# An eight-core Flamingo block: every stage's order written out flat, some weight halves split in one operation

## What was changed

The head, body and tail of each attention layer are replaced by one written-out list per layer, and the lists of all other stages are rewritten. The arithmetic steps are the same; they stand in another order, so the order of the weight tiles differs too (layer 0 uses the value tile first). `HI` and `LO` in capitals split both halves of a tile in one operation if the queue stands at a first half; there are 79 `hi`, 63 `HI`, 63 `lo` and 68 `LO` words, and a word that finds nothing free does nothing. The steps `MASK`, `HOT`, `GATES` and `ROPE` stand elsewhere, and `WARM` words, in all 108 units before, are 96 after, counted by their third field (35 for 24 in the start, 17 for 26 in feed-forward 0, 20 for 25 in feed-forward 1, 0 for 3 in feed-forward 2, 24 for 32 in layer 3).

```diff
--- before.py
+++ after.py
@@ -293,31 +293,36 @@
 
 
 
-START = """LN:a0 WARM:q1:8:9 TURN:a0 hi hi lo WARM:q1:8:10 TURN:ctx SPREAD:a0 WARM:q1:6:11 lo SPREAD:ctx hi GATES hi lo hi"""
-HEAD = ("""lo hi QUERIES:0:0 VALUES:0:0 hi hi lo lo hi VALUES:0:1 lo hi lo KEYS:0:0 hi hi lo lo lo lo KEYS:0:1 QTURN:0:0 hi""",
-        """BLANK QUERIES:1:0 lo lo hi hi QROPE:0 lo QROPE:1 QUERIES:1:1 hi QTURN:1:0""",
-        """lo SPREAD:a2 QUERIES:2:0 VALUES:2:0 VALUES:2:1 hi hi hi lo lo lo hi lo KEYS:2:0 KEYS:2:1 hi hi QTURN:2:0 lo""")
-BODY = ("""lo hi q lo w s o t n v hi hi hi hi x lo lo""",
-        """hi lo q w s lo n o r t hi lo v lo hi hi""",
-        """lo q w hi s lo n o t v hi""")
-TAIL = ("""lo QUERIES:0:7 hi ROPE PTURN:0:5 SCORES:0:6 WO:0:4 lo hi hi SCALE:0:6 QTURN:0:7 lo PV:0:5 PTURN:0:6 hi SCORES:0:7
-    SCALE:0:7 WO:0:5 lo hi lo lo lo hi PV:0:6 lo KEYS:1:0 hi lo PTURN:0:7 hi WO:0:6 lo PV:0:7 hi hi lo lo VALUES:1:0
-    WO:0:7 hi""",
-        """PTURN:1:5 SCORES:1:6 QTURN:1:7 WO:1:4 lo lo SCALE:1:6 hi PV:1:5 hi SCORES:1:7 PTURN:1:6 lo hi WO:1:5 SCALE:1:7 PV:1:6
-    lo lo PTURN:1:7 hi PV:1:7 lo WO:1:6 hi WO:1:7 lo hi hi""",
-        """lo QUERIES:2:3 hi SCORES:2:2 PTURN:2:1 QTURN:2:3 WO:2:0 lo hi SCALE:2:2 lo hi PV:2:1 PTURN:2:2 hi SCORES:2:3 lo lo
-    SCALE:2:3 PV:2:2 WO:2:1 hi lo hi PTURN:2:3 lo WO:2:2 PV:2:3 hi lo WO:2:3 hi hi lo hi""")
-BESIDE = """- - MASK HOT - -"""
-FEED0 = """lo OUT:0 LN:f0 VALUES:1:1 hi KEYS:1:1 hi hi hi lo WARM:p:11:0 QUANT0 lo QTURN0:0 lo QTURN0:1 KROPE:0 lo GATE0 QUANT0I
-    WARM:p:15:1 hi hi KTURN:0 QTURN0:2 hi hi KROPE:1 lo hi DOWN0 KTURN:1 hi LN:a1 TURN:a1 lo hi"""
-FEED1 = """OUT:1 LN:f1 lo WARM:v:11:3 TURN:f1 lo MEAN1 LORA1 hi lo ROUTE1 SCORE1 COEF1 hi hi lo BASE1 hi HTURN1 BASE1LO lo lo hi
-    UP1 hi ADD1 WARM:v:14:4 hi LN:a2 hi lo TURN:a2 lo lo"""
-FEED2 = """CONTEXT3:0 OUT:2 LN:f2 WARM:v:3:25 TURN:f2 CONTEXT3:1 ROUTE2 hi lo BIAS2 BASE2 HTURN2 BASE2LO ADD2 hi CONTEXT3:2
-    CONTEXT3:3 CONTEXT3:4"""
-MIX = """hi LN:a3 hi lo hi hi WARM:v:8:23 FORWARD3:0 FORWARD3:1 INVERSE3:0 lo INVERSE3:1 TOP3:0 WARM:v:20:22 REST3:0 TOP3:1 lo
-    PICK3:0 REST3:1 lo PICK3:1 NORM3:0 WTURN3:0 NORM3:1 MIX3:0 WTURN3:1 RESULT3:0 MIX3:1 lo RESULT3:1 SUM3 WARM:p:4:24"""
-FEED3 = """LN:f3 TURN:f3 lo lo GATE3:0 hi hi lo GATE3:1 lo hi lo HTURN3:0 hi GATE3:2 lo GATE3:3 HTURN3:1 hi hi lo HTURN3:2 lo hi
-    GATE3:4 hi lo hi HTURN3:3 DOWN3:0 lo lo HTURN3:4 GATE3:5 hi DOWN3:1 lo HTURN3:5 DOWN3:2 ADD3"""
+START = """LO LN:a0 WARM:q1:8:9 lo TURN:a0 SPREAD:a0 hi WARM:q1:14:102 TURN:ctx HI WARM:q1:13:103 lo SPREAD:ctx HI LO hi LO hi lo
+    VALUES:0:0 VALUES:0:1 LO hi lo hi lo"""
+LAYER0 = """QUERIES:0:0 QUERIES:0:1 QTURN:0:0 HI hi LO KEYS:0:0 hi hi hi LO KEYS:0:1 QTURN:0:1 hi HI lo QUERIES:0:2 SCORES:0:0 lo
+    QUERIES:0:3 LO hi LO SCORES:0:1 QTURN:0:2 SCALE:0:0 SCALE:0:1 LO QUERIES:0:4 PTURN:0:0 lo hi hi HI hi SCORES:0:2 QTURN:0:3 lo lo
+    LO HI HI HI hi PV:0:0 QUERIES:0:5 PTURN:0:1 hi SCORES:0:3 SCALE:0:2 HI hi HI QTURN:0:4 MASK LO QUERIES:0:6 PV:0:1 PTURN:0:2 HI
+    SCORES:0:4 SCALE:0:3 hi LO QTURN:0:5 lo HI WO:0:0 WO:0:1 PV:0:2 LO lo PTURN:0:3 hi HI SCALE:0:4 SCORES:0:5 WO:0:2 LO PV:0:3
+    PTURN:0:4 lo lo LO HI HOT QTURN:0:6 lo QUERIES:0:7 PV:0:4 HI SCALE:0:5 lo SCORES:0:6 QTURN:0:7 LO SCALE:0:6 HI hi KEYS:1:0 GATES
+    PTURN:0:5 SCORES:0:7 hi LO lo hi SCALE:0:7 WO:0:3 PV:0:5 hi lo HI hi ROPE KROPE:0 PTURN:0:6 LO WO:0:4 HI PV:0:6 PTURN:0:7 lo LO
+    LO WO:0:5 LO LO lo hi lo PV:0:7 HI LO hi lo WO:0:6 hi hi hi lo hi HI HI lo HI HI LO HI HI WO:0:7 OUT:0"""
+FEED0 = """LN:f0 VALUES:1:0 QUANT0 HI KTURN:0 lo lo hi lo HI LO VALUES:1:1 QTURN0:0 QTURN0:1 WARM:p:2:105 GATE0 KEYS:1:1 hi QUANT0I hi
+    KROPE:1 QTURN0:2 lo HI DOWN0 WARM:p:15:104 LO"""
+LAYER1 = """LN:a1 TURN:a1 LO QUERIES:1:0 HI HI KTURN:1 BLANK QROPE:0 LO hi QROPE:1 HI LO hi QUERIES:1:1 HI hi QTURN:1:0 QUERIES:1:2
+    SCORES:1:0 hi QUERIES:1:3 QROPE:2 QTURN:1:1 hi LO HI HI SCALE:1:0 HI lo QUERIES:1:4 QTURN:1:2 HI hi QROPE:3 LO PTURN:1:0
+    SCORES:1:1 SCORES:1:2 HI QUERIES:1:5 QROPE:4 LO HI HI hi SCALE:1:1 QTURN:1:3 QROPE:5 lo SCALE:1:2 HI PV:1:0 QUERIES:1:6 lo
+    QTURN:1:4 PTURN:1:1 QROPE:6 lo hi HI hi SCORES:1:3 LO QTURN:1:5 PV:1:1 WO:1:0 hi HI PTURN:1:2 SCORES:1:4 SCALE:1:3 QUERIES:1:7
+    QTURN:1:6 hi LO QROPE:7 lo HI LO hi PV:1:2 SCALE:1:4 PTURN:1:3 SCORES:1:5 hi SCALE:1:5 WO:1:1 lo PV:1:3 HI lo lo WO:1:2
+    PTURN:1:4 lo HI SCORES:1:6 SCALE:1:6 lo hi PV:1:4 QTURN:1:7 hi PTURN:1:5 HI lo WO:1:3 SCORES:1:7 LO lo lo PV:1:5 PTURN:1:6 hi
+    SCALE:1:7 HI WO:1:4 PV:1:6 PTURN:1:7 hi LO hi WO:1:5 lo PV:1:7 LO lo HI hi LO LO LO LO hi WO:1:6 LO WO:1:7 OUT:1 LO"""
+FEED1 = """LN:f1 TURN:f1 WARM:v:7:106 LO LO LO MEAN1 HI hi LO LORA1 ROUTE1 SCORE1 COEF1 BASE1 HTURN1 BASE1LO lo UP1 HI lo WARM:v:13:107 hi
+    hi ADD1 HI"""
+LAYER2 = """LN:a2 TURN:a2 LO hi SPREAD:a2 hi QUERIES:2:0 HI VALUES:2:0 KEYS:2:0 KEYS:2:1 LO hi LO HI QTURN:2:0 hi VALUES:2:1 hi hi lo
+    QUERIES:2:1 hi LO SCORES:2:0 LO QTURN:2:1 QUERIES:2:2 HI SCALE:2:0 SCORES:2:1 QTURN:2:2 PTURN:2:0 SCALE:2:1 QUERIES:2:3 LO
+    PV:2:0 PTURN:2:1 hi SCORES:2:2 lo QTURN:2:3 lo lo SCALE:2:2 lo PV:2:1 LO hi HI lo WO:2:0 SCORES:2:3 SCALE:2:3 PTURN:2:2 WO:2:1
+    hi LO PV:2:2 PTURN:2:3 lo HI hi LO HI PV:2:3 HI LO lo lo WO:2:2 HI WO:2:3 LO LO hi OUT:2"""
+FEED2 = """LN:f2 TURN:f2 CONTEXT3:0 BIAS2 ROUTE2 BASE2 HI lo BASE2LO HTURN2 ADD2"""
+MIX = """LN:a3 lo LO CONTEXT3:1 CONTEXT3:2 hi CONTEXT3:3 CONTEXT3:4 FORWARD3:0 FORWARD3:1 INVERSE3:0 INVERSE3:1 TOP3:0 REST3:0 LO TOP3:1
+    PICK3:0 WARM:v:15:108 NORM3:0 WTURN3:0 lo LO REST3:1 PICK3:1 NORM3:1 hi MIX3:0 LO lo hi WTURN3:1 RESULT3:0 LO hi MIX3:1
+    RESULT3:1 SUM3"""
+FEED3 = """LN:f3 hi WARM:v:7:110 TURN:f3 LO GATE3:0 HI LO HI LO GATE3:1 hi lo HTURN3:0 lo hi GATE3:2 lo hi GATE3:3 HTURN3:1 lo HTURN3:2 HI
+    hi lo LO hi GATE3:4 LO hi HI HTURN3:3 GATE3:5 DOWN3:0 lo HTURN3:4 DOWN3:1 LO HTURN3:5 WARM:v:1:109 DOWN3:2 ADD3 WARM:p:1:111"""
 
 
 def step_of(word):
@@ -329,35 +334,12 @@
 
 
 def words(text):
-    return [w if w in ("hi", "lo") else step_of(w) for w in text.split()]
-
-
-def attention(lay):
-
-    n, ahead = GROUPS[lay], AHEAD[lay]
-    beside = BESIDE.split()
-    of_group = {"q": ("QUERIES", ahead), "t": ("QTURN", 1), "s": ("SCORES", 0), "n": ("SCALE", 0), "r": ("QROPE", ahead),
-                "w": ("PTURN", -1), "v": ("PV", -1), "o": ("WO", -2)}
-    steps = words(HEAD[lay])
-    for p in range(n - 2):
-        for word in BODY[lay].split():
-            if word in ("hi", "lo"):
-                steps.append(word)
-            elif word == "x":
-                steps += words(beside.pop(0).replace("-", ""))
-            else:
-                kind, distance = of_group[word]
-                if 0 <= p + distance < n:
-                    steps.append((kind, p + distance) if word == "r" else (kind, lay, p + distance))
-    return steps + words(TAIL[lay])
+    return [w if w in ("hi", "lo", "HI", "LO") else step_of(w) for w in text.split()]
 
 
 def plan():
 
-    main = words(START)
-    for lay, feed in enumerate((FEED0, FEED1, FEED2)):
-        main += attention(lay) + words(feed)
-    main += words(MIX) + words(FEED3)
+    main = [step for stage in (START, LAYER0, FEED0, LAYER1, FEED1, LAYER2, FEED2, MIX, FEED3) for step in words(stage)]
 
     tiles, last_use = [], {}
     for step in main:
@@ -369,28 +351,30 @@
     his = [("HI", i, h) for i in range(len(tiles)) for h in range(2)]
     los = [("LO", i, h) for i in range(len(tiles)) for h in range(2)]
 
-    def split(queue, before=None):
+    def split(queue, whole=False, before=None):
 
         while queue and (before is None or queue[0][1] <= before):
             kind, i, h = queue[0]
+            own = [(kind, i, n) for n in range(h, 2 if whole else h + 1)]
             free = i < SPLIT_SLOTS or last_use[tiles[i - SPLIT_SLOTS][0]] in used
-            if kind == "HI" and not free or kind == "LO" and ("HI", i, h) not in used:
+            if kind == "HI" and not free or kind == "LO" and any(("HI",) + w[1:] not in used for w in own):
                 assert before is None
                 return
-            steps.append(queue.pop(0))
-            used.add(steps[-1])
+            steps.append((kind, i, 2) if len(own) == 2 else own[0])
+            del queue[:len(own)]
+            used.update(own)
             if before is None:
                 return
 
     for step in main:
-        if step == "hi":
-            split(his)
-        elif step == "lo":
-            split(los)
+        if step in ("hi", "HI"):
+            split(his, step == "HI")
+        elif step in ("lo", "LO"):
+            split(los, step == "LO")
         else:
             for tile in tiles_of(step):
-                split(his, tiles.index(tile))
-                split(los, tiles.index(tile))
+                split(his, before=tiles.index(tile))
+                split(los, before=tiles.index(tile))
             steps.append(step)
             used.add(step)
     assert not his and not los
@@ -421,6 +405,8 @@
 
```

(8 more changed lines are left out.)

## What the kernel has to compute

```python
x = x + tanh(g_xattn[0]) * L0_xattn(layernorm(x), ctx, Wq, Wk, Wv, Wo)       # 32 heads of 128, 4 KV heads, keys = ctx ++ x
x = x + tanh(g_ffn[0])   * L0_ffn(layernorm(x), ...)                         # dynamic quantisation, 256 inner, SwiGLU
x = x + tanh(g_xattn[1]) * L1_xattn(layernorm(x), ctx, ctx, pos, mask, ...)  # 32 heads, 8 KV heads, rotary, mask
x = x + tanh(g_ffn[1])   * L1_ffn(layernorm(x), W_org, lora_down, lora_up, lora_keys, Wq)  # 8 LoRA experts
x = x + tanh(g_xattn[2]) * L2_xattn(layernorm(x), ctx, Wq, Wk, Wv, Wo)       # 16 heads of 96
x = x + tanh(g_ffn[2])   * L2_ffn(layernorm(x), W_base, b_base, W_router, A, B)            # top-2 router
x = x + tanh(g_xattn[3]) * L3_autocorrelation(layernorm(x), ctx, ctx)        # Fourier correlation, top 8 lags
x = x + tanh(g_ffn[3])   * L3_ffn(layernorm(x), w_gate_up, w_down)           # SwiGLU, 1376 inner
```

## Where the time went without the edit

| | us |
|---|---|
| time, median of 3 runs | 325.09 (324.94 to 338.01) |
| span of the profiled execution, slowest core | 321.9 |
| spans of the 8 cores | 320.3 to 321.9 |
| PE busy | 295.8 (92%) |
| DVE busy | 248.6 (77%) |
| ACT busy | 207.2 (64%) |
| POOL busy | 47.9 (15%) |
| HBM traffic | 68.04 MB, 211 GB/s |

### Profiler output for the unedited kernel

How to read it: one execution, slowest core, us unless ns; L and a number is a source line. 1 busy time by engine, 2 the same in 40 slices (tenths; PEclk the granted TensorE clock), 3 DMA queues, 4 the chain that set the end, 5 groups by cost and what they waited for, 6 DMA issues and landing times.

```text
span 321.9 us, 4725 instructions; the slowest of 8 cores (320.3 to 321.9 us)
## 1 busy us (share of the span) xinstructions
PE 295.8 (92%) x1630; PEld 247.9 (77%) x1630; DVE 248.6 (77%) x411; ACT 207.2 (64%) x435; POOL 47.9 (15%) x47
## 2 busy tenths in 40 slices
PE   4988999999999886989999989899989998998995
PEld 4878888878788774877888878789988765876883
DVE  2488758888799789989999866774687657888892
ACT  1779677888965556555988883353788653842670
POOL 0000111111120124143333310000012112000000
PEclk9999999999999996999999999999999999999999
DMA  5999999998559844568987555366446750320000
GB/s 165 330 324 344 330 347 345 344 333 317 198 171 311 310 166 164 160 233 274 331 287 269 199 186 195 130 204 220 169 148 245 245 198 1 131 100 3 0 0 33
DMA packets 11112, 68.04 MB, mean 211 GB/s; under 512 B 1360, under 2 KB 1744, under 8 KB 4048
## 3 DMA queue, kind: packets, MB, share of 16 engines
q1 hardware_dynamic: 11088, 67.74, 61.7%
HBM read 67.47 MB, written 0.26 MB: 210 GB/s over the span
## 4 chain that ended last, share of the span: by engine, by line
PE 55%; DVE 18%; ACT 10%; DMA 6%; issue 5%; POOL 2%; SPq 2%; ACTq 0%; DVEq 0%; POOLq 0%
PE bank_o L623 17%; PE bank_q L623 11%; DVE split L1217 7%; DMA raw<-in_weights 6%; PE bank_q L605 4%; ACT prob L1087 4%; PE bank_s L623 3%; PE bank_v L779 3%; PE bank_s L758 3%; ACT split L1018 2%; PE bank_p L767 2%; DVE bias L1336 2%; PE bank_v L642 2%; SPq L552 1%; ACT OT L1018 1%
## 5 line engine op out<-in xcount | busy, mean ns | idle before, releaser
L1217 DVE TENSOR_TENSOR split<-raw,split 128x1024 fp32r<-128x1024 f32 (+2 forms) x130 | 149.4, 1179 | 17.1 <-ACT split L1018 16.8
L1018 ACT ACTIVATE split<-raw 128x1024 fp32r<-128x1024 f32 (+2 forms) x130 | 124.1, 1001 | 16.7 <-PE bank_o L623 7.7
L623 PE MATMUL bank_o<-split,OT 128*128 128x512 f32 (+1 forms) x240 | 60.9, 403 | 0.8 <-ACT OT L1018 0.8
L623 PE MATMUL bank_q<-split,zT 128*128 128x512 f32 (+1 forms) x240 | 59.8, 397 | 1.3 <-ACT KT L1018 1.3
L623 PEld LDWEIGHTS bank_q<-split,zT 128*128 128x128 f32 x240 | 44.3, 188 | 10.4 <-ACT KT L1018 1.7
L623 PEld LDWEIGHTS bank_o<-split,OT 128*128 128x128 f32 (+1 forms) x240 | 44.0, 189 | 10.7 <-issue 1.2
L1087 ACT ACTIVATE prob<-bank_s,bias 128x128 f32<-128x128 f32 (+1 forms) x80 | 26.6, 347 | 21.3 <-DVE bias L1336 21.1
L1598 POOL TENSOR_TENSOR prob<-prob,sinv 128x512 f32<-128x512 f32 (+1 forms) x20 | 18.3, 914 | 138.2 <-DVE sinv L1345 138.2
L1582 POOL TENSOR_TENSOR qn<-rotary 128x512 f32<-128x512 f32 x9 | 19.2, 2135 | 24.8 <-DVE rotary L1299 22.6
L779 PE MATMUL bank_v<-PT,V 128*128 128x256 f32 (+1 forms) x80 | 20.7, 381 | 1.3 <-DVE OT L1352 1.1
L758 PE MATMUL bank_s<-KT,QT 128*128 128x128 f32 (+2 forms) x160 | 20.8, 273 | 0.1
(11 more groups left out here) (217 smaller groups left out, 404.6 us busy)
## 6 DMA issues: line engine op xcount, KB each, us to landing
raw<-in_weights SPq DMA_DIRECT2D x54, 1024.0 KB, 7.7
raw<-in_weights SPq DMA_DIRECT2D x7, 768.0 KB, 4.6
inv<-in_ffn SPq DMA_DIRECT2D x1, 1152.0 KB, 24.7
four<-in_fourier SPq DMA_DIRECT2D x1, 832.0 KB, 8.7
rope_sb<-in_rope SPq DMA_DIRECT2D x1, 512.0 KB, 21.4
raw<-in_weights SPq DMA_DIRECT2D x1, 512.0 KB, 4.4
raw<-in_weights SPq DMA_DIRECT2D x1, 384.0 KB, 4.4
route_sb<-in_route SPq DMA_DIRECT2D x1, 324.0 KB, 9.0
```

What stands on the lines that cost most here:

```text
L623: mm = pe.matmul(out, lhs[i][a], rhs[i][b], start=first and i == a == b == 0, stop=last and i == len(lhs) - 1 and (a, b) == passes[2][:2])
L1018: act.activation(dst, src, ACT.Copy, **scaled).then_inc(act_done, one(step, event))
L1217: dve.tensor_tensor(w[:, 1, half(i, h)], raw[i % RAW_SLOTS][:, half(i, h)], f(w[:, 0, half(i, h)]), ALU.subtract).then_inc(dve_done, one(s ...
```

## On the chip

New time over old: 0.9912, so faster.

| | before | after |
|---|---|---|
| time, us | 325.01 (324.25 to 338.01, 4 runs) | 322.11 (322.00 to 322.23, 4 runs) |
| span of the profiled execution, slowest core | 321.9 | 320.2 |
| spans of the 8 cores | 320.3 to 321.9 | 316.7 to 320.2 |
| PE / DVE / ACT / POOL busy | 295.8 / 248.6 / 207.2 / 47.9 | 295.4 / 246.1 / 205.3 / 65.8 |

The ratio is 0.9912, with a 95% interval of 0.9885 to 0.9938: faster by 0.9%, where 2.2% was forecast. PE's busy time hardly moves (295.8 to 295.4 us). The Trainium skill (Trainium Kernel Development and Optimization, Performance Expectations) calls matmul busy time a bad metric for how close a kernel is to the roofline, because matmuls are pipelined; here it fell by 0.4 us where the time fell by 2.9.

A forecast was written before the change was run, and what follows sets the result against it. The prediction held the attention layers bound by PE, DVE and ACT in turn. From 325 us it took 3.5 for fixed costs and 5 for the order, and added 1.5 for queued evictions: 318 us, range 309 to 327.

The forecast's parts named there:

- The order: Layers 0 and 1: queries and scores running further ahead fill a third of PE's bubbles, about 5 us gained.
- the count of 18 weight tiles: Layer 0: 16 query and output tiles and 2 for keys and values, 18 x 2.80 = 50 us of PE.
- The fixed cost of an operation: Joined splits: 45 of 65 tiles save 5.0 us on DVE, 8.1 on ACT; 2.5 and 1 us reach the end.
- Evictions behind a whole split: Evictions queue behind a whole split of about 2.4 us, a loss of 1.5 us.
- The clock: Part of the slower case: fewer warm matmuls lower the clock around a feed-forward; 333 us; chance of slower 0.12.

## Review

### Why the prediction had the sign right and the size wrong

**The main cause.** The change gains 5.0 to 5.5 us by its order and gives about a third of this back by its joined splits, which were forecast to gain. Most of what is given back is TensorE's clock: two low stretches in layer 2 (3.3 us on the slowest cores), behind waits for GpSimd that the joined splits hold up, and one in the mix (1.6 us). On undisturbed cores of one chip the kernel before spanned 321.75 us at the median, the new order with every tile still split in two operations 316.25, and the change as it is 317.85. The time is that of the slowest core, and it fell from 325.0 to 322.1 us: the slowest core spanned 323.3 us before (the median of seven executions), 320.4 with the change, and 318.4 with all tiles in halves.

**The order, forecast at 5 us: right in size, half right in its mechanism.** Measured are 5.0 to 5.5 us. The prediction saw about 9 us of gaps of TensorE in layer 0 and as much in layer 1, a third of which queries and scores running ahead would fill. The traces before have 2.3 to 3.1 us of idle TensorE in layer 0 (16 to 100 us), and those after have none: this part fits the forecast, from a smaller stock, as the count of 18 weight tiles left out two products for layer 1 that also stood there. Layer 1 gained next to nothing by the order (75.1 us with all tiles in halves, and 75.15 before on the three cores with the shortest low stretch of the clock or none). The other part wasn't foreseen: one of these two products, a value product (12 matmuls, 2.80 us), left the end of layer 0 for the first feed-forward, where TensorE waits for VectorE. With that product alone put back the kernel took 325.2 us, a ratio of 0.9991 to the kernel before, and its median span rose by 3.0 us: 2.2 us came back in layer 0 and 1.1 us in the feed-forward, where TensorE idled for 3.2 us, the clock fell behind it (0.52 over the next 3.5 us, by and large at the 1.2 GHz level) and the next 16 matmuls took 3.47 instead of 2.13 us. So the size was met partly by luck. The rest of the gain was not taken apart by a run.

**The fixed cost of an operation, forecast at 3.5 us of gain: this is the step that failed.** The prediction took the time of two starts saved by splitting a tile at once for time off the end. The saving a pair was under-read (195 ns on VectorE and 203 on ScalarE, where 111 and 180 were taken), the count over-read (31 and 25 pairs, 45 taken); busy time fell by 2.5 and 1.9 us, where 5.0 and 8.1 were forecast. This matters little, since the saving does not reach the end. In the new order the joined splits make the median span 1.6 us longer and the slowest core 2.0. On a core at the full clock in layer 2 the joining costs 1.7 us there (49.7 for 48.0) and gains 0.9 in layer 1 and 0.8 ahead of the first feed-forward; the clock decides the rest, 1.6 us in the mix and up to 3.3 in layer 2. In the old order, with only those halves joined that already stood side by side (34 and 38 pairs), the median span rose from 321.3 to 325.5 us, a loss of 4.2 us. There VectorE's waits for ScalarE's split in the first 108 us rose from 6.6 to 13.5 us: two halves are also a pipeline between two engines. That this wait makes the 4.2 us is the reading of the trace and was not tested.

**Evictions behind a whole split, forecast at 1.5 us of loss: the sign was right, the main victim another.** The forecast wait is seen where halves were joined in the old order: ScalarE waited 14.1 us for row maxima where it had waited 9.5. In the changed kernel the victim that counts is GpSimd, which the prediction left out; the profile before has it busy for only 15% of the span. A 128x512 scaling by GpSimd takes 1.04 us, 1.93 us if it meets halves, and 3.00 us if it starts just behind a joined split of 2.26 us. With such splits made to wait for the scaling, the four scalings of layer 2 fell back to 1.04 us and layer 2 from 49.7 to 48.7 us, which shows the cause. The order has a part in it too, as it puts low splits directly behind the reciprocals: the 20 scalings take 18.3 us before, 26.4 in the new order with all tiles in halves and 30.8 with the joined splits.

The Trainium skill (SBUF — State Buffer, Who interferes with whom) says that a VectorE operation with two inputs in SBUF contends with a GpSimd operation that reads SBUF, and that this contention is an exclusive lock. The scalings agree both ways: behind a joined split GpSimd ends 0.9 us after it, and where it came in between two halves the second half took 2062 ns and not 1194. The sums of layer 1 fit less well: behind the start of a joined split of 2.28 us, with 2.05 us of it left, a sum of 2.12 us took 3.21, only 1.09 longer.

**The clock, named in the prediction as the way to a slower end.** It was right that the clock can fall, and placed it wrongly: the change shortens the low stretch around the first feed-forward (6.8 us on the slowest core before, 3.4 after) and adds new ones in layer 2, behind 1.7 and 1.5 us of TensorE waiting for the held scaling. In layer 2 each low stretch costs 1.6 us; the layer takes 49.7, 51.3 or 53.0 us on cores with none, one or two. Of eight cores two to three had two, and the slowest counts. With warm matmuls ahead of the two waits every undisturbed core took 49.7 us, and the one execution with eight such cores 319.6 us. A low stretch costs less elsewhere: before, the one of 6.8 us made layer 1 longer by 0.5 to 1.0 us. The mix has one too, on all eight cores: 20.0 us, where it takes 18.4 without. With all tiles in halves it was there on two of ten cores, behind the same wait of 1.5 us of TensorE for GpSimd; why it comes on more cores with the joined splits stays open.

**The sum.** Forecast: 5 us by the order and 3.5 - 1.5 = 2 by the joining, 7 in all. Measured by the experiments: 5.0 to 5.5 gained by the order and 1.6 to 2.0 lost by the joining, and the time fell by 2.9. By the stretches of the slowest cores of the two profiles: -7.6 before layer 2 (the order for the most part; some 0.9 of it is the joining in layer 1), +4.3 in layer 2 (-0.7 by the order, +1.7 by the joined splits and +3.3 by the clock), +1.3 in the mix and +0.2 in the rest, together -1.8. The 1.1 us between this and the 2.9 probably lie in which execution was profiled: the slowest core before spanned 321.9 us in the profiled one, and 322.8 to 325.2 in seven others. What held those cores up no trace shows. The range of 309 to 327 us held the time; the change was less than half of what was forecast.

### What to carry to other kernels

Ask first what idle time of the limiting engine another stage's work could fill: one product moved from a stage where TensorE is full to one where it waits was worth 3.0 us, as much as the whole change in the end. Count a longer operation not only by the fixed cost that it saves, but by who is shut out while it runs: the next engine in the pipeline, the evictions behind it, and GpSimd, whose own busy share says nothing about it. And with eight cores the time is that of the slowest, so an idle stretch that lets the clock fall on only some of them costs in full.

### What the runs showed of the hardware

- GpSimd's scaling of 128x512 float32 (two inputs in SBUF) takes 1.04 us alone, 1.93 beside two VectorE splits of 1024 columns and 3.00 beside one of 2048 columns (2.26 us). Between two halves it comes in, and the second half then takes 2062 ns and not 1194. A sum of 128x512, 2.12 us alone, takes 3.21 if it starts 0.23 us behind the start of a joined split of 2.28 us.
- The same program has low stretches of the granted clock on some cores and not on others: behind the same TensorE waits of 1.7 and 1.5 us core 6 was at 0.51 for 3.4 us twice and core 2 stayed at 1.00. Behind 3.2 us of idle TensorE, in the kernel with one product put back, all eight cores fell to the same level.
- A split of 2048 columns took 2319 ns on VectorE and 1917 ns on ScalarE, against 1257 to 1294 and 1060 to 1065 ns for 1024 columns.
